# Sparse attention's search for the median score: paired counts, a bound from the mean, and a tile handed over halfway

**Profiler page.** How to read it: one execution, slowest core, us unless ns; L and a number is a source line. 1 busy time by engine, 2 the same in 40 slices (tenths; PEclk the granted TensorE clock), 3 DMA queues, 4 the chain that set the end, 5 groups by cost and what they waited for, 6 DMA issues and landing times. The chain is left out here.

```text
span 13496.0 us, 166156 instructions
## 1 busy us (share of the span) xinstructions
PE 9294.6 (69%) x55802; PEld 5827.8 (43%) x55802; DVE 9115.5 (68%) x15996; ACT 6906.4 (51%) x12024; POOL 3762.2 (28%) x7640
## 2 busy tenths in 40 slices
PE   4555543444544543669998899555699999997777
PEld 4555532333332333334444444454455555554333
DVE  5666637999999998456666666466566666665566
ACT  0010016988888988115555555211366666665444
POOL 6777702322322322420000000111122222222333
PEclk8887855555555555559999999655799999998888
DMA  2333200000000000332222222111000000000433
GB/s 89 97 97 95 87 5 4 3 4 3 3 4 3 3 3 3 86 67 39 36 39 36 37 38 35 31 35 31 12 5 4 6 6 6 6 6 14 82 73 74
DMA packets 490276, 439.76 MB, mean 33 GB/s; under 512 B 335985, under 2 KB 398103, under 8 KB 487143
## 3 DMA queue, kind: packets, MB, share of 16 engines
q1 hardware_dynamic: 440263, 296.62, 10.6%
q0 software_dynamic: 49312, 134.45, 3.3%
HBM read 347.07 MB, written 83.80 MB: 32 GB/s over the span
## 5 line engine op out<-in xcount | busy, mean ns | idle before, releaser
L1190 ACT ACTIVATE cs_junk_a<-cs_s,cs_cand 128x1056 bf16<-128x1056 f32 (+1 forms) x2080 | 2408.9, 1158 | 353.7 <-PEq L54 213.4
L2730 PE MATMUL es_ps_s<-es_qt,es_kz 128*128 128x352 f32 (+1 forms) x6912 | 2218.0, 476 | 95.0 <-issue 50.8
L2644 DVE TENSOR_SCALAR_CACHE_REDUCE es_sc<-es_ps_s 128x1056 f32<-128x1056 f32 (+1 forms) x1152 | 1445.3, 1256 | 995.7 <-PE es_ps_s L2730 995.1
L1137 DVE TENSOR_SCALAR_CACHE_REDUCE cs_junk_d<-cs_s,cs_cand 128x1056 bf16<-128x1056 f32 x1664 | 2082.8, 1306 | 42.6 <-issue 25.0
L1896 ACT ACTIVATE ds_pt<-ds_ps 128x512 f32<-128x512 f32 (+2 forms) x2624 | 1418.7, 567 | 1090.9 <-PE ds_ps L1815 710.1
L1685 DVE TENSOR_REDUCE ds_mx<-ds_ps 128x2 f32<-128x1024 f32 (+3 forms) x1536 | 1422.3, 954 | 664.6 <-PE ds_ps L1654 489.0
L2620 ACT ACTIVATE es_ex<-es_sc,es_nmax 128x1056 bf16<-128x1056 f32 (+1 forms) x1152 | 1352.9, 1174 | 973.7 <-DVE es_sc L2644 969.0
L2730 PEld LDWEIGHTS es_ps_s<-es_qt,es_kz 128*128 128x128 f32 (+1 forms) x6912 | 1284.1, 188 | 878.7 <-issue 179.4
L362 POOL DMA_INDIRECT as_g<-in_fmap,as_idx x1024 | 1205.3, 1177 | 436.2 <-issue 308.4
L1811 PE MATMUL ds_ps<-ds_q,ds_ky 99*128 99x512 bf16 (+4 forms) x5376 | 1024.4, 269 | 159.5 <-issue 108.5
L1037 PE MATMUL cs_ps_s<-cs_eye,cs_s 128*128 128x128 f32 (+1 forms) x1296 | 290.0, 404 | 929.6 <-ACT cs_s L1028 929.6
(11 more groups left out here) (503 smaller groups left out, 16804.3 us busy)
## 6 DMA issues: line engine op xcount, KB each, us to landing
fs_gb_all<-gates_t SPq DMA_DIRECT2D x96, 704.0 KB, 10.3
ds_q<-qk SPq DMA_DIRECT2D x384, 132.0 KB, 3.8
attended<-ds_ot SPq DMA_DIRECT2D x256, 70.1 KB
hs_ot<-attended SPq DMA_DIRECT2D x64, 280.5 KB
as_gq<-in_a_qfeat SPq DMA_DIRECT2D x16, 1024.0 KB
as_g<-in_fmap,as_idx POOLq DMA_INDIRECT x1024
ds_ky<-qk SPq DMA_DIRECT2D x384, 33.0 KB, 3.8
qk<-gs_hi SPq DMA_DIRECT2D x64, 165.0 KB, 2.1
```

What stands on the lines that cost most here:

```text
L1137: dve.tensor_scalar(junk_d[:, t], s[:, of, t], cand[:, of, t:t + 1], None, ALU.is_ge, ALU.add, accum_out=cnt[:, of, t:t + 1]).then_inc(s_c ...
L1190: act.activation(junk_a[0:n, t - ACT_TILES[0][0]], s[0:n, of, t], ACT.Sign, bias=cand[0:n, of, t:t + 1], scale=-1.0, accum_out=cnt[0:n, of ...
L2644: dve.tensor_scalar(sc[0:n, u % NB], ps_s[0:n, u % 2, :, 0:PART], -0.125, None, ALU.mult, ALU.min, accum_out=nmax[0:n, t, h:h + 1]).then_i ...
L2730: last = pe.matmul(ps_s[0:n, u % 2, j, 0:PART], kz[:, p % 2, hh, t // 3, 128 * (t % 3):128 * (t % 3) + n], qt[:, p % 2, j, :], start=True, ...
```

**Old kernel.**

- median of three executions: 13493.92 us
- profiled execution, and its span: 13497.81 us, 13496.0 us
- DVE busy (VectorE): 9115.5 us, 68%
- ACT busy (ScalarE): 6906.4 us, 51%
- PE busy (TensorE): 9294.6 us, 69%
- POOL busy (GpSimd): 3762.2 us, 28%
- counts of VectorE, line 1137: 1664 of 1306 ns
- counts of ScalarE, line 1190: 2080 of 1158 ns

**Reference program.**

```python
scores = jnp.einsum('bqd,bkd->bqk', q, k) / jnp.sqrt(jnp.float32(d_k))
topk = int(SPARSITY * scores.shape[-1])          # 0.5 * 1056
thr = jax.lax.top_k(scores, topk)[0][..., -1:]
sparse_mask = (scores >= thr).astype(scores.dtype)
attn = jax.nn.softmax(scores * sparse_mask, axis=-1)
out = jnp.einsum('bqk,bkd->bqd', attn, v)
return out @ W_out + b_out
```

**Patch.** VectorE now counts five tiles in rounds 0 to 11 and four after. Four of them go in couples, (2, 0) and (3, 1): a plain comparison writes 2048 or 0 for each score of the second tile as a bf16 mark, and one fused pass compares the first tile, adds the marks and sums. The sum is 2048 times the second count plus the first, and the new function halve takes it apart (the constant ROUNDER makes the addition round to a multiple of 2048). Tile 4, the lone one, is counted by VectorE until round 11, and by ScalarE from round 12 on, which waits for VectorE's last candidate of it. ScalarE thus counts four tiles in rounds 0 to 11 and five after. The search's lower bound is no longer the row's minimum but twice its mean less its maximum, with a small slack; the mean comes from nine one-column products on TensorE of the queries with the sum of the keys, which ScalarE accumulates as it copies the keys.

```diff
-DVE_TILES = (0, 1, 2, 3)
-ACT_TILES = ((4, 5), (6, 7, 8))
+COUPLES = ((2, 0), (3, 1))
+LONE = 4
+HANDED_AT = 12
+FIELD = 2048.0
+ROUNDER = 1.5 * 2.0 ** 34
+SLACK = 2.0 ** -13
+
+
+def act_tiles(r):
+
+    return ((5, 6), (7, 8)) if r < HANDED_AT else ((LONE, 5, 6), (7, 8))
...
         def keep_keys(act):
             act.wait_ge(s_k, 1)
-            act.activation(kt[:], ps_s[:, 0, :, 0:PIECE], ACT.Copy).then_inc(s_kt, 1)
+            act.activation(kt[:], ps_s[:, 0, :, 0:PIECE], ACT.Copy, accum_out=ksum[:]).then_inc(s_kt, 1)
 
...
-            dve.wait_ge(s_sk, t + 1)
-            chain(dve.tensor_reduce(low[0:n, to, t:t + 1], s[0:n, to, t], axis=AX, op=ALU.min))
 
         def intervals(dve, chain, to):
+
+            dve.wait_ge(s_sk, NT)
+            dve.wait_ge(s_tot, 1)
+            twice = 2.0 * 0.125 / SEQ
             chain(dve.tensor_scalar(nshift[:, to], top[:, to], 0.0, -1.0, ALU.max, ALU.mult))
+            chain(dve.tensor_scalar(mean[:, 0:8], ps_m[:, 0, SUMS:SUMS + 8], twice, None, ALU.mult))
+            chain(dve.tensor_scalar(mean[0:TAIL, 8:9], ps_m[0:TAIL, 0, SUMS + 8:SUMS + 9], twice, None, ALU.mult))
+            chain(dve.scalar_tensor_tensor(size[:, 0], top[:, to], -1.0, top[:, to], ALU.mult, ALU.max))
+            chain(dve.scalar_tensor_tensor(size[:, 1], mean[:], -1.0, mean[:], ALU.mult, ALU.max))
+            chain(dve.tensor_tensor(low[:, to], mean[:], top[:, to], ALU.subtract))
+            for i in range(2):
+                chain(dve.scalar_tensor_tensor(low[:, to], size[:, i], -SLACK, low[:, to], ALU.mult, ALU.add))
             chain(dve.tensor_tensor(rng[:, to], top[:, to], low[:, to], ALU.subtract))
             chain(dve.scalar_tensor_tensor(cand[:, to], rng[:, to], 0.5, low[:, to], ALU.mult, ALU.add))
 
         def queries(act):
             act.wait_ge(s_q, 1)
             act.activation(qt[:], ps_s[:, 1, :, 0:PIECE], ACT.Copy).then_inc(s_qt, 1)
+
+        def sums(pe):
+            pe.wait_ge(s_vk, 1)
+            for t in range(NT):
+                n = height(t)
+                last = pe.matmul(ps_m[0:n, 0, SUMS + t:SUMS + t + 1], qt[:, 128 * t:128 * t + n], ksum[:], start=True, stop=True)
+            last.then_inc(s_tot, 1)
 
...
+                if t == 2:
+                    sums(pe)
                 if t >= 2:
...
+        def count_pairs(dve, of, r):
+
+            for p, (_, b) in enumerate(COUPLES):
+                dve.tensor_scalar(marks[:, p], s[:, of, b], cand[:, of, b:b + 1], FIELD, ALU.is_ge, ALU.mult).then_inc(s_mk, 1)
+            for p, (a, _) in enumerate(COUPLES):
+                dve.wait_ge(s_mk, 2 * r + p + 1)
+                dve.scalar_tensor_tensor(junk_p[:, p], s[:, of, a], cand[:, of, a:a + 1], marks[:, p], ALU.is_ge, ALU.add,
+                                         accum_out=both[:, p:p + 1]).then_inc(s_cp, 1)
+
+        def count_lone(dve, of):
+            dve.tensor_scalar(junk_d[:], s[:, of, LONE], cand[:, of, LONE:LONE + 1], None, ALU.is_ge, ALU.subtract,
+                              accum_out=less[:, 2:3]).then_inc(s_cl, 1)
+
+        def halve(dve, chain, of, r):
+
+
+            lone = r < HANDED_AT
+            d = slice(0, 5 if lone else 4)
+            a = slice(2, 5 if lone else 4)
+            dve.wait_ge(s_cp, 2 * (r + 1))
+            chain(dve.tensor_scalar(whole[:], both[:], -float(KEEP), ROUNDER, ALU.add, ALU.add))
+            chain(dve.scalar_tensor_tensor(less[:, 0:2], whole[:], ROUNDER, both[:], ALU.subtract, ALU.subtract))
+            chain(dve.scalar_tensor_tensor(hit[:, of, 0:2], both[:], FIELD * KEEP, rng[:, of, 0:2], ALU.is_ge, ALU.mult))
+            if lone:
+                dve.wait_ge(s_cl, r + 1)
+            chain(dve.scalar_tensor_tensor(hit[:, of, a], less[:, 0:a.stop - 2], -float(KEEP), rng[:, of, a], ALU.is_le, ALU.mult))
+            chain(dve.scalar_tensor_tensor(low[:, of, d], hit[:, of, d], 0.5 ** (r + 1), low[:, of, d], ALU.mult, ALU.add))
+            if r + 1 == HANDED_AT:
+                dve.scalar_tensor_tensor(cand[:, of, d], rng[:, of, d], 0.5 ** (r + 2), low[:, of, d], ALU.mult, ALU.add).then_inc(s_hand, 1)
+                dve.wait_ge(s_hand, 1)
+            elif r + 1 < ROUNDS:
+                chain(dve.scalar_tensor_tensor(cand[:, of, d], rng[:, of, d], 0.5 ** (r + 2), low[:, of, d], ALU.mult, ALU.add))
+
...
-                    d = slice(0, len(DVE_TILES))
                     for r in range(ROUNDS):
-                        for t in DVE_TILES:
-                            dve.tensor_scalar(junk_d[:, t], s[:, of, t], cand[:, of, t:t + 1], None, ALU.is_ge, ALU.add,
-                                              accum_out=cnt[:, of, t:t + 1]).then_inc(s_cd, 1)
-                        dve.wait_ge(s_cd, len(DVE_TILES) * (r + 1))
-                        chain(dve.scalar_tensor_tensor(hit[:, of, d], cnt[:, of, d], float(KEEP), rng[:, of, d], ALU.is_ge, ALU.mult))
-                        chain(dve.scalar_tensor_tensor(low[:, of, d], hit[:, of, d], 0.5 ** (r + 1), low[:, of, d], ALU.mult, ALU.add))
-                        if r + 1 < ROUNDS:
-                            chain(dve.scalar_tensor_tensor(cand[:, of, d], rng[:, of, d], 0.5 ** (r + 2), low[:, of, d], ALU.mult, ALU.add))
+                        count_pairs(dve, of, r)
+                        if r < HANDED_AT:
+                            count_lone(dve, of)
+                        halve(dve, chain, of, r)
...
-                        for g, tiles in enumerate(ACT_TILES):
+                        for g, tiles in enumerate(act_tiles(r)):
                             a = slice(tiles[0], tiles[-1] + 1)
                             n = 4 * r
-                            pool.wait_ge(s_ca[g], len(tiles) * (r + 1))
+                            pool.wait_ge(s_ca[g], 2 * (r + 1) + (max(0, r + 1 - HANDED_AT) if g == 0 else 0))
...
+                            if (r, g) == (HANDED_AT, 0):
+                                act.wait_ge(s_hand, 1)
                             for t in tiles:
                                 n = height(t)
-                                act.activation(junk_a[0:n, t - ACT_TILES[0][0]], s[0:n, of, t], ACT.Sign, bias=cand[0:n, of, t:t + 1], scale=-1.0,
+                                act.activation(junk_a[0:n, t - LONE], s[0:n, of, t], ACT.Sign, bias=cand[0:n, of, t:t + 1], scale=-1.0,
                                                accum_out=cnt[0:n, of, t:t + 1]).then_inc(s_ca[g], 1)
```

More of the change, by code:

```diff
@@ L821 @@
 KEEP = SEQ // 2
+SUMS = 448
 ROUNDS = 26
 PIECE = 352
-DVE_TILES = (0, 1, 2, 3)
-ACT_TILES = ((4, 5), (6, 7, 8))
+COUPLES = ((2, 0), (3, 1))
[6 more added lines that the diff above has]
+    return ((5, 6), (7, 8)) if r < HANDED_AT else ((LONE, 5, 6), (7, 8))
 def height(t):
@@ L856, in l0_attention @@
         kt = k.sb("kt", [128, SEQ])
+        ksum = k.sb("ksum", [128, 1])
         v = k.sb("v", [128, 2, NT, C])
@@ L867, in l0_attention @@
         z = k.sb("z", [128, 2, NT])
-        junk_d = k.sb("junk_d", [128, 4, SEQ], BF16)
+        both = k.sb("both", [128, 2])
+        whole = k.sb("whole", [128, 2])
+        less = k.sb("less", [128, 3])
+        mean = k.sb("mean", [128, NT])
+        size = k.sb("size", [128, 2, NT])
+        marks = k.sb("marks", [128, 2, SEQ], BF16)
+        junk_p = k.sb("junk_p", [128, 2, SEQ])
+        junk_d = k.sb("junk_d", [128, SEQ], BF16)
         junk_a = k.sb("junk_a", [128, 5, SEQ], BF16)
@@ L891, in l0_attention @@
         s_sk = k.sem("scores_kept")
-        s_low = k.sem("lowest_scores")
-        s_rng = k.sem("intervals")
-        s_cd = k.sem("dve_counts")
+        s_tot = k.sem("score_sums")
+        s_mk = k.sem("tiles_marked")
+        s_cp = k.sem("pair_counts")
+        s_cl = k.sem("lone_counts")
+        s_hand = k.sem("lone_tile_handed")
         s_ca = [k.sem("act_counts_0"), k.sem("act_counts_1")]
@@ L923, in _ @@
                 chain(pool.memset(low[:], 0.0))
+                chain(pool.memset(mean[:], 0.0))
                 chain(pool.memset(cnt[:], 0.0))
```

**Estimate beforehand.** VectorE was taken to end each of 16 median-search passes of about 204 us. Minima, new bound's steps, rounds and root wait gave about -13 us a batch, -205 in all, 195 counted: 13,300 us, range 13,180 to 13,420.

**Effect.** The kernel now needs 1.1% less time.

The kernel takes 13352.7 us (median, 13348.91 to 13362.09) against 13496.92 us before (median of four executions, one more than above); the ratio is 0.9891, 95% interval [0.9874, 0.9908]. The gain is 144 us, where 195 us were forecast.

What follows compares the result with a forecast made beforehand.

Steps and rivals of the forecast that it cites:

- The minima: VectorE, each batch's search: nine minima go, 1.25 us each and 0.04 between, -11.6 us; the new bound's steps return +1.6.
- The rounds: VectorE's search rounds: 6.3 us with the lone tile, 5.0 without, against 5.65; twelve at +0.65, fourteen at -0.65, -1 us a batch.
- A mark: VectorE's marking pass over 1056 elements: about 0.71 us at 0.52 ns an element, about 0.65 us start to start.
- a joint sum: VectorE's fused pass in each couple: should cost what a count does, about 1.26 us.
- The danger that the bf16 mark would run at a count's pace: Slower case: 52 marks at 1.26 us add 32 us a batch, net +19, time near 13,790 us; chance of slower 0.11.
- The wait for the root: VectorE's wait for ScalarE's root, 5.2 us: should shrink by some 3 us, as ScalarE is then ahead.
- the forecast lead: ScalarE drops twelve counts of 1.16 us and reaches the handing-over before VectorE.
- VectorE's own sum: VectorE's savings in the median search taken together: about -13 us a batch, -205 us in all.
- Afterwards the two engines end nearly together, so some of this may be lost: End of each search pass, VectorE and ScalarE: of -205 us in all, 195 are counted.

**Why the prediction was right, and where its sum was not.**

**The main cause.** The kernel became faster because the nine minima of a batch left VectorE, which ended every pass of the search: with the bound from the mean alone, and the counts as before, it took 13313.3 us against 13501.7 us, a ratio of 0.9866 [0.985, 0.9883]. The whole change has 0.9891 [0.9874, 0.9908]. The paired counts and the handed tile alone came to 0.9989 [0.9979, 0.9999].

**The minima, right and a little too small.** The forecast took nine of 1.29 us out of a pass and put 1.6 us of small steps back, -10 us. The bound alone shortened a pass from 204.0 to 192.7 us, -11.3 us. Most of the difference is that a minimum delayed what came next by more than its own time: with it, 2.57 us passed from the copy of a tile's scores to the next round, without it 1.18 us, so each cost 1.39 us.

**The rounds, nearly right.** They were forecast at 6.3 us with the lone tile and 5.0 without, -1 us over a pass. They take 6.26 and 5.16 us against 5.65 before, so twelve and fourteen of them add 0.5 us. A mark was put at 0.71 us from shorter operations and took 0.763; a joint sum was put at a count's price and took 1.312 us against 1.306. The danger that the bf16 mark would run at a count's pace did not come true.

**The wait for the root, right in size, its reason only in part.** It was to shrink by some 3 us a pass, because ScalarE, with twelve counts fewer, would reach the handing-over ahead of VectorE. It went from 5.2 to 0.5 us. But in the changed kernel ScalarE is not ahead there: it waited for the handed candidate once, 3.2 us. With a plain count in place of each joint sum it waited there 4.3 us in every pass. So the forecast lead existed in the counts, and ScalarE's waits for candidates used it up.

**Taken together, VectorE's own sum was near.** Its terms add up to -14.0 us a pass; the forecast wrote them as about -13. Where nothing held VectorE up (a plain count in place of the joint sum), a pass took 188.2 us, 15.8 less than before.

**The step that failed: "Afterwards the two engines end nearly together, so some of this may be lost".** From its terms' 14.0 us the forecast went down to 12.2 us a pass (195 / 16), so it allowed 1.8 us for this. In the changed kernel ScalarE and GpSimd end last, VectorE stands idle 7.2 us a pass ahead of its first marks (2.7 before its first counts, before the change), and of 15.8 us only 10.1 arrive: 5.7 us a pass, some 90 us over 16, are lost. The forecast added up ScalarE's counts and left out the engine between its rounds. GpSimd makes ScalarE's next candidates, and in a round of its trace read row by row GpSimd's small steps stretch from about 0.2 us to 1.1 us under a joint sum and to 0.8 us under the marks, so ScalarE waits 14 us a pass for candidates. Two kernels that relieve GpSimd in different ways agree: with the second input of the joint sums taken away the time was 13256.4 us, and with the joint sums kept and GpSimd's five steps cut to two it was 13256.9 us, against 13352.7 us for the change.

The Trainium skill's page "SBUF — State Buffer" has this in its section "Who interferes with whom": "A DVE instruction with two SBUF inputs contends with a GpSimd instruction that reads SBUF". The trace agrees: GpSimd's steps of 1.10 and 1.16 us end with the joint sums they began under. The same section counts a plain tensor_scalar, but not the form that also writes its accumulator, among those that can hold GpSimd up; here a step took 0.82 us under the marks, and steps under the accumulating counts of before some 0.2 us.

**It could have been read before.** VectorE's mask is also an operation with two inputs from SBUF, and in the trace of the kernel before it held up a GpSimd step in the same way. Timeline of before, GpSimd's row and VectorE's (start us, duration us):

```profile
4021.61 1.26 POOL L1172 TENSOR_TENSOR cs_low<-cs_low,cs_hit 128x3 f32<-128x3 f32 x1
...
4021.50 1.31 DVE L1023 SCALAR_TENSOR_TENSOR cs_s<-cs_s,cs_low 32x1056 f32<-32x1056 f32 x1
```

There it cost nothing, as ScalarE was early and masks come in nine rounds of 26. The change made such passes two a round, in all 26.

**What was luck.** The rounds and the root were forecast to bring 4 us a pass beside the minima's 10. With a plain count in place of each joint sum they bring about as much (188.2 us a pass, against 192.7 with the bound from the mean alone); in the changed kernel they bring nothing (193.9). The time still lies in the range because the minima carried the gain, and because the range, 120 us to either side, was wide enough for a loss that the forecast had hardly allowed for.

**What to carry to other kernels.**

Before replacing one-input passes of VectorE by two-input ones, look at what GpSimd does beside them: a stretched step in the trace of before tells the price, and the chain of steps between two rounds, not GpSimd's busy share (35% after the change), tells whether it matters. Price the parts of a change apart: here one part had the whole gain. When the engine that ends a stage is relieved, name the one that will end it next, with everything that feeds it.

**What the runs showed of the hardware that was not expected.**

VectorE's joint sums show no price for what runs beside them: they took 1312 ns with GpSimd's five steps running and 1312 ns with two. What stretched were GpSimd's steps. In a round of the changed kernel read row by row, each stretched step ended within 0.1 us of the end of the VectorE operation under which it began. It can be worse: in another round a step of 128x2 that began at 3953.11 us, under the marks, lasted 3.75 us and ended with the second of the two joint sums behind them (3956.76 us).
